# Four graph layers with expert layers between them: every stage but the last is closed without GpSimd's drain

**Trace summary.** How to read it: one execution, slowest core, us unless ns; L and a number is a source line. 1 busy time by engine, 2 the same in 40 slices (tenths; PEclk the granted TensorE clock), 3 DMA queues, 4 the chain that set the end, 5 groups by cost and what they waited for, 6 DMA issues and landing times. The chain is left out here.

```text
span 2185.4 us, 34765 instructions
## 1 busy us (share of the span) xinstructions
PE 1711.3 (78%) x10640; PEld 1340.4 (61%) x10640; DVE 1324.2 (61%) x3204; ACT 1014.4 (46%) x1189; POOL 404.8 (19%) x436
## 2 busy tenths in 40 slices
PE   4598689988882788769999949951698897899485
PEld 2244455555552667659999947751455676799464
DVE  4644899999998433555666651115424545688455
ACT  2422799999993333333333315430332343655221
POOL 1000000000002434421333342237001001003224
PEclk9799899999995699879999979985798799999788
DMA  2886322222241144494000016741000000301142
GB/s 84 329 320 256 85 56 56 56 56 56 56 117 39 42 125 120 136 290 137 10 12 12 10 47 184 198 120 48 1 0 22 0 0 0 80 11 54 43 113 65
DMA packets 178579, 188.41 MB, mean 86 GB/s; under 512 B 72698, under 2 KB 159467, under 8 KB 174406
## 3 DMA queue, kind: packets, MB, share of 16 engines
q1 hardware_dynamic: 163357, 145.61, 22.1%
q0 software_dynamic: 14576, 39.44, 6.4%
q10 hardware_dynamic: 576, 2.52, 0.3%
HBM read 124.08 MB, written 64.28 MB: 86 GB/s over the span
## 5 line engine op out<-in xcount | busy, mean ns | idle before, releaser
L747 ACT ACTIVATE head_loop_step<-head_loop_scores,head_loop_turn_bigd 128x1664 fp8e4<-128x1664 f32 x240 | 380.0, 1671 | 0.1
L832 PE MATMUL psum<-head_loop_masked,head_loop_parts 128*102 128x512 fp8e4 (+1 forms) x1664 | 330.1, 352 | 56.7 <-DVE head_loop_masked L788 55.0
L832 PEld LDWEIGHTS psum<-head_loop_masked,head_loop_parts 128*102 128x102 bf16 x1664 | 186.4, 131 | 196.3 <-issue 101.9
L788 DVE TENSOR_TENSOR head_loop_masked<-head_loop_step,edge 128x416 uint32<-128x416 uint32 x416 | 227.5, 587 | 7.2 <-ACT head_loop_step L747 6.8
L1236 ACT ACTIVATE cosine_probs<-psum 128x512 f32<-128x512 f32 x169 | 100.9, 597 | 207.5 <-PE psum L1397 205.2
L807 DVE TENSOR_SCALAR head_loop_step<-head_loop_scores,head_loop_negd 128x1664 uint8<-128x1664 f32 x176 | 190.5, 1082 | 0.7 <-DVE head_loop_negd L769 0.7
L1397 PE MATMUL psum<-normed_t,g_qt 128*128 (+1 forms) x684 | 178.2, 384 | 3.7 <-DVEq L1263 3.7
L1420 PEld LDWEIGHTS psum<-g_x,cosine_masked 128*128 128x128 f32 x1352 | 174.8, 191 | 10.1 <-issue 1.8
L1420 PE MATMUL psum<-g_x,cosine_masked 128*128 128x129 f32 x1352 | 180.2, 276 | 0.1
L1270 DVE SCALAR_TENSOR_TENSOR cosine_masked<-edge,cosine_probs 128x512 f32<-128x512 f32 (+1 forms) x169 | 121.0, 716 | 83.7 <-ACT cosine_probs L1236 39.6
L1811 PE MATMUL psum<-g_hp,weighted_weights 128*128 128x129 f32 x1352 | 159.4, 278 | 7.4 <-DVE weighted_weights L1752 7.1
(11 more groups left out here) (435 smaller groups left out, 2911.2 us busy)
## 6 DMA issues: line engine op xcount, KB each, us to landing
normed<-in_adj SPq DMA_DIRECT2D x12, 1664.0 KB, 8.8
g_a<-in_adj SPq DMA_DIRECT2D x11, 1664.0 KB, 8.7
expert_slots<-zero SPq DMA_DIRECT2D x1, 14336.0 KB, 54.4
block_results<-zero SPq DMA_DIRECT2D x1, 14336.0 KB, 52.7
head_loop_scores<-head_scores SPq DMA_DIRECT2D x16, 832.0 KB, 4.6
head_loop_parts<-head_parts SPq DMA_DIRECT2D x16, 663.0 KB, 7.3
head_parts<-g_xall SPq DMA_DIRECT2D x1, 5304.0 KB, 20.8
edge<-in_adj SPq DMA_DIRECT2D x3, 1664.0 KB, 10.5
```

Of the source, the lines that this page charges most:

```text
L747: nc.scalar.activation(ST[:, slot, :].bitcast(FP8), SB[:, q, :], ACT.Sigmoid, bias=BT[:, q, j:j + 1], scale=BIG, saturate=False).then_inc( ...
L788: nc.vector.tensor_tensor(ME[:, (T * q + j) % MRING, :].rearrange("p (t i) -> p t i", i=P).bitcast(U32), ST[:, slot, :].rearrange("p (t i) ...
L832: last = nc.tensor.matmul(K.PS[0:C, 4 * q + b, 0:n], XH[:, q, j, :], ME[:, slot, at:at + n].bitcast(FP8), start=(j == 0), stop=(j == T - 1))
```

**Timings so far.**

| | before |
|---|---|
| median of 3 runs | 2186.11 us (2185.01 to 2186.78) |
| profiled execution: its own time | 2187.25 us |
| profiled execution: span | 2185.4 us |
| TensorE (PE) busy | 1711.3 us (78%) |
| VectorE (DVE) busy | 1324.2 us (61%) |
| ScalarE (ACT) busy | 1014.4 us (46%) |
| GpSimd (POOL) busy | 404.8 us (19%) |
| mean granted TensorE clock | 0.893 |

**Reference program.**

```python
x = x + L0_gnn(layernorm(x), adj)   # 8 heads, leaky relu, masked softmax, elu
x = x + L0_ffn(layernorm(x))        # 8 experts, the best 2 of each node, gelu
x = x + L1_gnn(layernorm(x), adj)   # cosine attention, masked softmax
x = x + L1_ffn(layernorm(x))        # 8 experts, the best 2 of each node, gelu
x = x + L2_gnn(layernorm(x), adj)   # additive scores, masked softmax
x = x + L2_ffn(layernorm(x))        # 32 experts, the best 1, relu
x = x + L3_gnn(layernorm(x), adj)   # additive scores, leaky relu, masked softmax
x = x + L3_ffn(layernorm(x))        # 8 experts, the best 1, capacity 520, relu
```

**Change tried.** Executed, that is 21 of the 22 stage ends (the place at L254 runs six times, those at L459 and L542 twice). All hunks are the same; three of the 14:

```diff
@@ cosine_stage, L1221
-        with nc.Block() as block:
+        with nc.Block(no_gpsimd_drain=True) as block:
```

**Effect.** The kernel needs nearly the same time, 0.21% less.

| | before | after |
|---|---|---|
| median of 20 runs each | 2188.24 us (2184.25 to 2193.62) | 2183.85 us (2179.86 to 2188.36) |
| ratio, 95% interval | | 0.9979 (0.9971 to 0.9986), 3.1 to 6.3 us less |
| profiled execution: its own time | 2187.25 us | 2188.36 us |
| profiled execution: span | 2185.4 us | 2186.6 us |

The profiled execution of after was the slowest of its 20, and its span is longer than that of before. The spans therefore can't be compared; the stages can. With the new barrier every engine has two semaphore records at an end, its arrival and its release; with the old one only GpSimd has two.

What follows compares the result with a forecast made beforehand. The last engine to arrive at each stage end was taken to set the next stage's start. From 2186.11 us, two drains save 2.8 + 2.2 and the barrier costs 0.4, so 4.6 us less: 2181.5 us, range 2179.0 to 2184.8.

Steps and rivals of the forecast that it cites:

- the drain behind the routing attention (L1221): End of the routing attention stage: GpSimd's drain ends at 1303.3, SyncE arrives at 1300.5; without it about 2.8 us earlier.
- the drain behind the last attention (L1573): End of the last attention stage: GpSimd's 2.17 us drain starts after VectorE is done; leaving it out gains 2.2 us.
- the barrier's form: At 21 stage ends: the barrier without the drain costs 0.02 us more each, 0.4 us in all.
- a drain counts only where it ends after every other engine's arrival: At 21 stage ends: the last engine to arrive sets the next start; only L1221 and L1573 gain, 2.8 and 2.2 us.
- The longest drain: At L2267: GpSimd's 22.342 us drain ends at 903.4, VectorE arrives at 904.9, so the drain is hidden.
- a second exchange of 0.3 us at each end: Rival at every changed end: the new barrier adds 6.3 us, more than the 5.0 us saved, giving 2187.4 us.

**Why the prediction was right in its time and wrong in its terms.**

The kernel became faster by 4.4 us (2188.24 to 2183.85 us over 20 runs each, ratio 0.9979, 0.9971 to 0.9986), and 4.6 us was forecast: what two drains hang over the other engines, less a dearer barrier. The time of 2183.85 us lies 2.3 us above the forecast of 2181.5 us, which started from 2186.11 us, the median of three runs; it lies within the range. The sign and the size were right, but the sum lacked terms on both sides that nearly cancelled, and that was luck. The gain is made up as follows, by the stage ends, loops and drain records of single executions:

| term | forecast, us | measured, us |
|---|---|---|
| the drain behind the routing attention (L1221) | -2.8 | -2.8 |
| the drain behind the last attention (L1573) | -2.2 | -2.2 |
| the drain of the last stage, not changed | 0 | +2.1 |
| the barrier's form, 21 ends | +0.4 | +2.2 |
| loop of the 32 experts | 0 | -2.8 |
| loop of the routing attention | 0 | -0.9 |
| stage of the last attention, besides its drain | 0 | +1.3 |
| sum | -4.6 | -3.1 |

The other 1.3 us of the measured 4.4 are not accounted for. The interval of the difference is 3.1 to 6.3 us, and some stages differ by more than that between single executions.

**Right: a drain counts only where it ends after every other engine's arrival.** The longest drain, 22.3 us at L2267, was hidden: with it gone VectorE still arrives last there. At L1221 the release came 3.0 us after SyncE's arrival before, and 0.3 us after it in the changed kernel. With that end alone changed the kernel took 2187.3 us against 2188.7 us, ratio 0.9988 (0.9977 to 0.9999).

**Wrong: that the 2.2 us at L1573 are gained.** The step assumed that a drain left out is work left out. Here it is put off: GpSimd's drain took about 83 ns for each indirect DMA (26 in 2.174 us, 40 in 3.313 us, both together in 5.444 us), and the last stage still has a drain. With only L1573 changed, its stage got 2.1 us shorter and the last drain 2.1 us longer, and the time stayed the same (ratio 0.9997, 0.9986 to 1.0009). With only L1221 changed, the next drain, at L2470, also grew (8.17 us in place of 6.03), but there it was hidden behind the other engines. Not every debt is passed on: with all ends but L1221, L1573 and the last changed, 88 DMAs were left undrained at L2267, and the next drain, at L1221, took the same 10.6 us as before. With the last drain removed too no drain is left to pay: 2176.2 us against 2188.7 us, ratio 0.9946, and 0.9956 in a second run.

**Mis-sized: the barrier's form.** The forecast allowed 0.02 us for each end. Twenty blocks of each form one behind the other took 0.45 and 0.52 us a block, so it is 0.07 us, 1.5 us over 21 ends. In the changed kernel itself two of the ends cost 0.45 us more each in place of 0.07, which makes 2.2 us. The danger of a second exchange of 0.3 us at each end, by which the kernel would have become slower, did not come about.

**Missing: instructions are added.** The new barrier gives four engines one semaphore instruction more per end. This is the largest part of the gain that was not forecast. The loop of the 32 experts, in which GpSimd does nothing, went from 8.83 to 8.59 us a turn. With every drain kept and one semaphore increment added per stage on VectorE alone, it did the same (stage 116.9 us in place of 119.6). With the increment on four engines the loop of the routing attention also got shorter, 191.8 us in place of 192.7; with VectorE's alone it took 192.4. The last attention stage lost 1.3 us, in waits of VectorE for ScalarE (14.9 us in place of 13.1). The loop of the experts and the last attention came out so in every kernel with an instruction more at 19 or more of the stages, and not in the kernel before or with L1221 or L1573 alone changed; the loop of the routing attention needed them on four engines. That they act by moving the code behind them is likely, but argued: no trace here shows addresses. One sign for it is the kernel with L1221 alone changed: in the fourth stage behind that end, with none of the ends between changed, VectorE's sequencer took 0.29 us from the back branch of the loop at L627 to its next record, where it took 0.16 us before (the turn stayed 8.65 us). At the loop of the experts this time fell from 0.32 us before to 0.19 us in the changed kernel.

So the drains and the barrier by themselves account for -2.8 - 2.2 + 2.1 + 2.2 = -0.7 us, and the added instructions for -2.8 - 0.9 + 1.3 = -2.4 us. The times of whole kernels agree within their intervals: with the end at L1221 alone and the end at L1573 alone changed, 1.4 and 0.1 us were gained, and 2.2 to 2.7 us in the three kernels that keep the drains at L1221 and L1573 and have the added instructions (in one of them the interval reaches zero). The main cause of the gain that can be named is thus a side effect of the added instructions, which the prediction did not have.

**What to carry to other kernels.**

Look at a barrier's drain where it ends, against the latest other arrival, and then ask where its work goes: what a left-out drain of GpSimd's DMAs would have done fell to the next drain at two ends here. Where that next drain is itself on the path, remove it too, or the gain of the one before it is lost. Any edit that adds or takes instructions can also change loops behind it; before a difference of some us is put down to the edit's purpose, compare the turns of loops that it should not touch, and add the same number of idle instructions without the edit as a control.

**What the runs showed of the hardware that was not expected.**

- GpSimd's drain took about 83 ns for each indirect DMA left to it, even when all of them had landed: at L1573 it starts after GpSimd's wait for its scattered rows and still takes 2.174 us for 26. From the end of GpSimd's last issue it took 4.32 us for 52 at L1221 and 7.26 us for 88 at L2267. The exception is L2470 in the kernel before, 4.87 us for 33. So a drain's record holds more than the wait for what is still running.
- Without drains, older indirect DMAs are worked off elsewhere: the drain at L1573 took 2.177 us also when no stage end before it had one, and the drain at L1221 took 10.6 us also when the 88 DMAs of L2267 were left to it. In both cases a release of semaphores (L117) and over 390 us lay between; which of the two matters was not found.
- The time from the end of one turn of a short loop to the first instruction of the next changed with instructions added elsewhere: at the loop of the 32 experts VectorE's idle time at this point, with nothing to wait for, was 4.7 us over 12 turns before and 1.9 us after. The Trainium skill, "Runtime: NRT & Kernel Launch", section "Instruction fetch mechanics", says that engines stream their instructions in blocks and that a taken branch to a block not held stalls. No run here shows where the blocks lie, so whether this is the cause stays open.
